# A chunked delta rule with mixture of experts: the first doubling round keeps two products on two PE quadrants, DVE sums the third, and the second batch row's values sit in crossed halves

## The chip, the cores and the metric

The kernel runs on one core of one Trainium2 chip. The metric is device time in microseconds. Five engines work side by side, each on an instruction stream of its own, and wait for one another through semaphores: PE (TensorE), DVE (VectorE), ACT (ScalarE), POOL (GpSimd) and SP (SyncE, which here only issues DMAs).

## The reference, cut to what matters

Two batch rows of 1024 tokens go through a gated delta rule (32 value heads, chunks of 64 tokens), then through an expert layer. The part that the change touches is this, per head and chunk:

```
A   = -(k_beta @ k.T * decay) * strict          # 64 x 64, strictly lower
Tm  = solve_triangular(eye - A, eye)            # (1 - A)^-1
u   = Tm @ v_beta
kcd = Tm @ (k_beta * exp(gc))
for each chunk:                                 # serial in the state St
    attn  = (q @ k.T) * decay
    v_new = u - kcd @ St
    out   = (q * exp(g)) @ St + attn @ v_new
    St    = St * exp(g_last) + (k * exp(g_last - g)).T @ v_new
```

## The kernel before

`setup` normalises the input, transposes it and makes the gates. At its end SP copies columns of them from one partition layout into another (`g_col`, `beta_col`, `last_col`, 12 DMAs), then writes rows to DRAM (`g_rows`, `e_rows`), and only then does the next stage begin. `delta_rule` is the main loop. `route`, `experts` and `combine` follow and are not touched.

`delta_rule` walks 16 head pairs (two value heads `u` that share a key head) by 8 blocks of two chunks, 128 bodies in all. A body handles the serial steps `st` (two chunks) of block `n`, and at the same time prepares block `n+1` (its inverse) and block `n+2` (its projections). The batch row is `b`, the chunk in the block is `p`. Each 128-partition tile holds the two heads as two halves of 64 partitions (`u_half`). The instruction order on each engine is written out by hand in a function `body`.

PE sees the array as four quadrants of 64x64, which the partition half of the operands and the partition half of the output choose. "Diagonal" below means that both halves are the same (0 to 0, 1 to 1), "crossed" that they differ.

The inverse is made by doubling. `make_l` (DVE) writes L, `turn_u` (PE) transposes it to U by 8 products with an identity on the two diagonal quadrants, `take_u` (ACT) copies U to SBUF. Then come six rounds (`a_round`): each squares U and L (8 products each, 4 quadrants) and multiplies the running product PROD by `plus_one` = 1 + L (8 more). ACT's `take_round` copies the result to SBUF, DVE's `add_one` makes the next `plus_one`. The output of row `b=1` lands in the other half in each round, so after an odd number of rounds it is crossed and after six it is back. In round 1 PROD is `plus_one` times an identity.

With the inverse, a step of the recurrence runs as: `read_state` (PE, K times state and Q times state), `make_r` (DVE), `values` (PE, inverse times r, 4 products), `take_values` (ACT copies the result to `vt`), `attend` (PE, 4 products on the diagonal), `grow` (PE, 8 products on all quadrants), `update` (DVE). `silu` with `i = 1` (DVE) writes the values `vs` that `turn` later transposes. POOL makes per-row scales (`norms`, `scales`) and the RMS factor of the output (`rms_factor`), from sums that ACT's `core_squares` leaves.

The body on PE, with the names that the texts use: `project_out`, `gram`, `read_state`, `turn`, `project`, `turn_u`, values one (the first call of `values`), `project`, `attend`, round 1, `grow`, `turn`, `project`, round 2, `project`, round 3, `turn_core`, `read_state`, round 4, values two (the second call), `project`, `attend`, round 5, `project_out`, `grow`, `sum_squares`, `project`, `turn_core`, round 6, `project_out`.

## Time and profile before

| | us |
|---|---|
| three runs | 3360.93, 3366.95 (median), 3368.62 |
| profiled execution, its own time | 3359.45 |
| its span, first to last instruction | 3357.7 |
| PE busy, of the span | 3066.2 |
| DVE, ACT, POOL busy | 2361.8, 1953.0, 1797.2 |

Main loop and setup make up nearly all of what the change can touch. The loop runs from about 130 to 2950 us, 128 bodies long. A PE row in the timeline counts each fp32 product twice (16 rows for 8 products), and gives start and length; the lengths overlap in the pipeline, so what a group costs is the distance from its start to the start of the next group, called its slot below.

### The profile page before, as it was taken

To read this page: it belongs to the slowest core of one execution; us is meant where nothing else is said; L and a number is where in the kernel's file an instruction comes from. 1 tells how busy PE (TensorE), PEld (TensorE's weight loads), DVE (VectorE), ACT (ScalarE), POOL (GpSimd) and SP (SyncE) were. 2 spreads that over 40 slices of the span, in tenths; PEclk is the share of its full clock that TensorE was granted. 3 is DMA by queue.
4 is the path that set the end of the run, shared out by engine and by line. 5 is a ranking of instruction groups with operands and counts; after the bars stand their busy time and mean duration, and the time that the engine had idled before them with its cause. 6 is when DMAs were issued, how large, how long until landed. Compare 5 with 4: busy or idle time off the path is not lost. (4 is left out here: it accounts for less than half of the span.)

```text
span 3357.7 us, 150552 instructions
## 1 busy us (share of the span) xinstructions
PE 3066.2 (91%) x57280; PEld 2420.7 (72%) x57280; DVE 2361.8 (70%) x5828; ACT 1953.0 (58%) x5384; POOL 1797.2 (54%) x3922
## 2 busy tenths in 40 slices
PE   3499999999999999999999999999999999965791
PEld 2477777777777777777777777777777777743470
DVE  2377777777777777777777777777777777776424
ACT  2266666666666666666666666666666666652001
POOL 1255556555555556555565555655556555550363
PEclk9699999999999999999999999999999999987655
DMA  9201110011000010001010101000101010111486
GB/s 120 55 15 29 22 28 21 25 22 25 25 25 20 24 26 19 29 16 31 19 31 16 30 19 28 22 25 20 25 25 25 21 25 25 19 27 32 117 200 133
DMA packets 113591, 122.49 MB, mean 36 GB/s; under 512 B 16436, under 2 KB 105492, under 8 KB 113044
## 3 DMA queue, kind: packets, MB, share of 16 engines
q1 hardware_dynamic: 107928, 113.84, 15.3%
q0 software_dynamic: 5632, 8.26, 1.4%
q8 instruction: 16, 0.26, 0.0%
q14 instruction: 15, 0.12, 0.0%
HBM read 103.65 MB, written 17.60 MB: 36 GB/s over the span
## 5 line engine op out<-in xcount | busy, mean ns | idle before, releaser
L868 DVE SCALAR_TENSOR_TENSOR conv<-raw,conv_w,conv 128x256 f32<-128x256 f32 x1560 | 773.7, 503 | 448.2 <-ACT conv L746 411.1
L1101 POOL TENSOR_TENSOR core_ms<-core_ss,q_scale 128x2 f32<-128x2 f32 x256 | 72.7, 284 | 1032.9 <-ACT squares L799 1032.9
L503 PE MATMUL bank<-xT,w_proj 128*128 (+1 forms) x2080 | 563.7, 394 | 45.0 <-DMA w_proj<-in_w_proj 45.0
L786 ACT COPY rounds<-pair_bank 128x768 f32<-128x768 f32 x516 | 409.1, 793 | 247.1 <-PE pair_bank L582 247.1
L920 DVE TENSOR_TENSOR plus_one<-rounds,ident_half 128x256 f32<-128x256 f32 x774 | 410.8, 531 | 198.9 <-ACT rounds L786 188.7
L582 PE MATMUL pair_bank<-rounds 64*64 64x64 f32 x18576 | 457.1, 225 | 3.0 <-ACT rounds L786 3.0
L582 PEld LDWEIGHTS pair_bank<-rounds 64*64 64x64 f32 x18576 | 370.8, 134 | 111.1 <-issue 111.1
L503 PEld LDWEIGHTS bank<-xT,w_proj 128*128 128x128 f32 x2080 | 356.2, 191 | 104.1 <-issue 67.4
L773 ACT ACTIVATE vb<-bank,v_scale 128x128 f32<-128x128 f32 x516 | 161.6, 369 | 439.9 <-PE bank L534 439.9
L582 PE MATMUL pair_bank<-rounds,plus_one 64*64 64x64 f32 x10320 | 282.5, 221 | 22.8 <-DVE plus_one L920 5.3
L653 PE MATMUL bank<-w_out,gated 128*128 128x256 f32 x1024 | 285.8, 401 | 9.1
L503 PE MATMUL bank<-xT,w_z 128*128 (+1 forms) x1032 | 291.3, 405 | 0.0
L1095 POOL TENSOR_TENSOR state_d<-state,s_dec 128x512 f32<-128x512 f32 x256 | 265.5, 1037 | 13.7 <-POOL q_scale L1078 13.6
L582 PEld LDWEIGHTS pair_bank<-rounds,plus_one 64*64 64x64 f32 x10320 | 225.1, 135 | 49.8 <-issue 49.8
L1049 POOL TENSOR_TENSOR rn<-ssq,pow_half 128x8 f32<-128x8 f32 x130 | 235.4, 1810 | 34.6 <-DVE ssq L897 34.6
L805 ACT ACTIVATE core_n<-bank,core_f 128x128 f32<-128x128 f32 x512 | 160.6, 367 | 143.6 <-POOL core_f L1109 143.6
L1087 POOL TENSOR_TENSOR qg<-kkq,e_blk 128x128 f32<-128x128 f32 x516 | 242.8, 501 | 0.0
L746 ACT ACTIVATE conv<-raw,conv_w 128x256 f32<-128x256 f32 x520 | 236.1, 501 | 8.4
L1107 POOL TENSOR_TENSOR core_rs<-core_var,pow_half 128x2 f32<-128x2 f32 x256 | 197.4, 771 | 21.3
L653 PEld LDWEIGHTS bank<-w_out,gated 128*128 128x128 f32 x1024 | 173.4, 189 | 44.9 <-issue 22.9
L503 PEld LDWEIGHTS bank<-xT,w_z 128*128 128x128 f32 x1032 | 174.9, 189 | 37.4 <-issue 22.0
L742 ACT COPY raw<-bank 128x512 f32<-128x512 f32 x260 | 155.2, 597 | 64.4 <-PE bank L503 64.4
(277 smaller groups left out, 6488.3 us busy)
## 6 DMA issues: line engine op xcount, KB each, us to landing
e_blk<-e_rows SPq DMA_DIRECT2D x260, 128.0 KB, 4.0
g_blk<-g_rows SPq DMA_DIRECT2D x262, 64.0 KB, 3.4
w_gate_up<-in_w_gate_up SPq DMA_DIRECT2D x64, 192.0 KB, 3.5
w_proj<-in_w_proj SPq DMA_DIRECT2D x17, 512.0 KB, 4.0
table<-zeros_wide SPq DMA_DIRECT2D x32, 264.0 KB, 9.6
part<-table SPq DMA_DIRECT2D x32, 256.0 KB, 10.5
w_down<-in_w_down SPq DMA_DIRECT2D x32, 192.0 KB, 4.3
w_z<-in_w_proj SPq DMA_DIRECT2D x17, 256.0 KB, 3.0
```

The source lines that it names most:

```text
L503: mm = te.matmul(bank[bk][:, place * 2 * BLK:(place + 1) * 2 * BLK], w, k.xT[:, kt, bass.ds(rr * 2, 2)].rearrange("p c b i -> p b c i"), s ...
L582: return te.matmul(rounds_out[u_half(o), b, p, out], left(b, p, u_half(h)), right(b, p, u_half(h)), start=True, stop=True)
L653: mm = te.matmul(bank[2][:, 0:H], gated[:, u].rearrange("p b i -> p (b i)"), w_out[:, u], start=(u == 0), stop=(u == 1))
L746: a.activation(conv[:, t], raw[:, t, :, 0:BLK], ACT.Copy, scale=conv_w[:, t, 0:1]).then_inc(s["tap_in"], 1)
L773: mm = a.activation(vb[:, 2 * q + p, b], bank[2][:, (2 + b) * P:(3 + b) * P], ACT.Copy, scale=v_scale[:, p, b:b + 1])
L786: a.copy(rounds[:, i % 2].rearrange("p b s w x -> p b (s w x)"), pair_bank[:, :, 0:6 * C]).then_inc(s["ul_out"], 1)
L868: v.scalar_tensor_tensor(out=conv[:, t], in0=raw[:, t, :, w:w + BLK], scalar=conv_w[:, t, w:w + 1], in1=conv[:, t], op0=ALU.mult, op1=ALU. ...
L920: v.tensor_tensor(plus_one[:].rearrange("p b s x -> p (b s) x"), rounds[:, i % 2, :, :, L_].rearrange("p b s x -> p (b s) x"), k.ident_hal ...
L1049: g.tensor_tensor(rn[:].rearrange("p k s b -> p (k s b)"), ssq[:].rearrange("p k s b -> p (k s b)"), k.pow_half[:], ALU.pow).then_inc(s["r ...
L1087: mm = g.tensor_tensor(qg[:, 2 * q + p, b], twice(kkq[:, q, b, p, 2]), e_blk[:, :, b, p * C:(p + 1) * C], ALU.mult)
L1095: g.tensor_tensor(f(state_d), f(state), s_dec[:, slot].rearrange("p b u -> p (b u)").unsqueeze(2).broadcast_to([P, 2 * B, D]), ALU.mult).t ...
L1107: g.tensor_tensor(core_rs[:], core_var[:], k.pow_half[:, 0:B], ALU.pow).then_inc(s["f_steps"], 1)
```

## The change

Round 1 becomes `first_round`: 16 products (U and L), all on the diagonal quadrants, and no PROD. DVE makes PROD of round 1 as U + 1 in `first_product`, and the `add_one` ahead of round 1 is gone. `take_round(m, 1)` copies U and L alone (512 elements a partition where it was 768). As there is one crossing less, rounds 2 to 6 leave row `b=1` crossed at the end. So `inv`, `r` and the values and scales that go into them are made crossed for `b=1`, and `values` crosses back: its four products now fall on four quadrants, and its output is spread over two PSUM banks. `silu` writes `vs` in four instructions of 128 elements instead of two of 256. In `setup`, eight more column DMAs (`g_crossed`, `beta_crossed`) stand ahead of the row DMAs on SP's queue.

```diff
@@ setup
+            for src, dst in ((g_hc, g_crossed), (beta_hc, beta_crossed)):
+                for u in range(2):
+                    for b in range(B):
+                        sp.dma_start(dst[u_half((u + b) % 2), b], src[u_half(b), u].rearrange("p j c -> p (j c)")).then_inc(s["cols_in"], 16)
...
-            v.tensor_scalar(to(k.half_beta), beta_col[:], 0.5, None, ALU.mult)
+            v.tensor_scalar(to(k.half_beta), beta_crossed[:], 0.5, None, ALU.mult)
...
-            v.tensor_tensor(to(k.minus_beta_eg), to(k.minus_beta), eg_col[:], ALU.mult)
+            v.scalar_tensor_tensor(out=to(k.minus_beta_eg), in0=beta_crossed[:], scalar=-1.0, in1=eg_col[:], op0=ALU.mult, op1=ALU.mult)
@@ delta_rule
+        last_banks = ctx.enter_context(nc.psum_tensor("last_banks", [P, 2, 512], F32))
+        bank[6], bank[7] = last_banks[:, 0], last_banks[:, 1]
-        values_out = bank[7][:, 0:B * D].rearrange("p (b d) -> p b d", b=B)
+        values_out = last_banks[:].rearrange("p o x -> p (o x)")[:, B * D:2 * B * D + B * D].rearrange("p (b x) -> p b x", b=B)[:, :, 0:D]
@@ PE
+            def first_round(m):
+                this = in_register(pe, m + 1)
+                ready()
+                pe.wait_ge(s["u_out"], this)
+                for out, left, right in ((U_, L_, U_), (L_, U_, L_)):
+                    for b in range(B):
+                        for p in range(2):
+                            for u in range(2):
+                                h = u_half(u)
+                                mm = te.matmul(rounds_out[h, b, p, out], rounds[h, 0, b, p, left], rounds[h, 0, b, p, right], start=True, stop=True)
+                mm.then_inc(s["squared"], 1)
@@ a_round
-                        h = (u + (i - 1) * b) % 2
+                        h = (u + i * b) % 2
...
+                if i == 2:
+                    pe.wait_ge(s["p1_ready"], this)
                 pe.wait_ge(s["one_added"], ones)
-                mm = product(PROD, plus, (lambda b, p, h: k.ident_half[h]) if i == 1 else at(PROD))
+                mm = product(PROD, lambda b, p, h: plus_one[h, b, p], at(PROD))
@@ read_state
-                        mm = te.matmul(bank[6][u_half(u), b * D:(b + 1) * D], kkq[:, slot // 2, b, slot % 2, 0], state[:, b, u], start=True, stop=True)
+                        mm = te.matmul(bank[6][u_half((u + b) % 2), b * D:(b + 1) * D], kkq[:, slot // 2, b, slot % 2, 0], state[:, b, u], start=True, stop=True)
@@ values
-                tiles(B, lambda b, h: te.matmul(values_out[h, b], inv[h, slot, b], r[h, b],
-                                                start=False, stop=True, skip_group_check=True)).then_inc(s["vt_done"], 1)
+                for u, b in ((0, 0), (1, 1), (1, 0), (0, 1)):
+                    h = u_half((u + b) % 2)
+                    mm = te.matmul(values_out[u_half(u), b], inv[h, slot, b], r[h, b], start=(b == 0), stop=True, skip_group_check=True)
+                mm.then_inc(s["vt_done"], 1)
@@ ACT, take_round
+                if i == 1:
+                    a.copy(rounds[:, 1, :, :, U_:PROD], rounds_out[:, :, :, U_:PROD]).then_inc(s["ul_out"], 1)
@@ DVE, silu
-                        mm = v.scalar_tensor_tensor(out=vs[:].rearrange("p b s u i -> p (b s) u i")[:, :, u], in0=by_step(th[:, V_ + u]), scalar=1.0,
-                                                    in1=by_step(conv[:, V_ + u]), op0=ALU.add, op1=ALU.mult)
+                        for b in range(B):
+                            of = lambda t: t[:, b].rearrange("p (s i) -> p s i", s=2)
+                            mm = v.scalar_tensor_tensor(out=vs[:, b, :, (u + b) % 2], in0=of(th[:, V_ + u]), scalar=1.0,
+                                                        in1=of(conv[:, V_ + u]), op0=ALU.add, op1=ALU.mult)
@@ DVE
+            def first_product(m):
+                dve.wait_ge(s["u_out"], m + 1)
+                v.tensor_tensor(rounds[:, 1, :, :, PROD].rearrange("p b s x -> p (b s) x"), rounds[:, 0, :, :, U_].rearrange("p b s x -> p (b s) x"),
+                                k.ident_half[:].unsqueeze(1).broadcast_to([P, 2 * B, C]), ALU.add).then_inc(s["p1_ready"], 1)
@@ DVE, body
                 make_r(st, slot)
-                add_one(m, 0)
+                first_product(m)
                 convolve(n + 2, 0)
```

PE's stream around round 1, first before the change. `pair_bank<-ident,rounds` is `turn_u`, `bank<-r,inv` is `values`, `bank<-vt,attnT` is `attend`, `bank<-vt,kdec` is `grow`; the counts are products.

```order
L564 MATMUL pair_bank<-ident,rounds 64x64 x8
L615 MATMUL bank<-r,inv 64x128 x4
L503 MATMUL bank<-xT,w_proj 128x256 x2
L623 MATMUL bank<-vt,attnT 64x128 x4
L67 ISA
L582 MATMUL pair_bank<-rounds 64x64 x16
L582 MATMUL pair_bank<-ident_half,plus_one 64x64 x8
L67 ISA
L636 MATMUL bank<-vt,kdec 64x128 x8
```

The same place in the changed kernel.

```order
L574 MATMUL pair_bank<-ident,rounds 64x64 x8
L638 MATMUL last_banks<-r,inv 64x128 x4
L513 MATMUL bank<-xT,w_proj 128x256 x2
L646 MATMUL last_banks<-vt,attnT 64x128 x4
L587 MATMUL pair_bank<-rounds 64x64 x16
L67 ISA
L659 MATMUL bank<-vt,kdec 64x128
L659 MATMUL last_banks<-vt,kdec 64x128
```

The 8 products of `ident_half,plus_one` are gone, and nothing is moved; which quadrants the other products use is not in these rows.

DVE's stream across the end of a body and the start of the next, before the change: `vs` is `silu`, `y_sum` is `add_y`, `zs` is `silu_z`, `inv` is `take_inverse`, the `rounds` rows are `make_l`, `conv` is `convolve`.

```order
L885 SCALAR_TENSOR_TENSOR vs<-th,conv 128x4x64 [waits turned,conv_tanhed]
L885 SCALAR_TENSOR_TENSOR vs<-th,conv 128x4x64
L956 ISA [waits y_projected]
L956 TENSOR_TENSOR y_sum<-bank,y_sum 128x256
L891 SCALAR_TENSOR_TENSOR zs<-thz,bank 128x512 [waits z_tanhed]
L925 COPY inv<-pair_bank 128x2x2x64 [waits inverted]
L907 SCALAR_TENSOR_TENSOR rounds<-bank,l_scale,dec 128x64 [waits decayed,cols_ready,grammed]
L907 SCALAR_TENSOR_TENSOR rounds<-bank,l_scale,dec 128x64 x3
L910 TENSOR_TENSOR attnT<-bank,dec 128x256
L931 SCALAR_TENSOR_TENSOR r<-bank,ks_scale,vb 128x128
L920 TENSOR_TENSOR plus_one<-rounds,ident_half 128x256 [waits l_ready]
L868 SCALAR_TENSOR_TENSOR conv<-raw,conv_w,conv 128x256 [waits tap_in]
```

The same stretch in the changed kernel.

```order
L912 SCALAR_TENSOR_TENSOR vs<-th,conv 128x2x64 [waits turned,conv_tanhed]
L912 SCALAR_TENSOR_TENSOR vs<-th,conv 128x2x64 x3
L985 ISA [waits y_projected]
L985 TENSOR_TENSOR y_sum<-bank,y_sum 128x256
L918 SCALAR_TENSOR_TENSOR zs<-thz,bank 128x512 [waits z_tanhed]
L954 COPY inv<-pair_bank 128x2x2x64 [waits inverted]
L934 SCALAR_TENSOR_TENSOR rounds<-bank,l_scale,dec 128x64 [waits decayed,cols_ready,grammed]
L934 SCALAR_TENSOR_TENSOR rounds<-bank,l_scale,dec 128x64 x3
L937 TENSOR_TENSOR attnT<-bank,dec 128x256
L960 SCALAR_TENSOR_TENSOR r<-last_banks,ks_scale,vb 128x128
L943 TENSOR_TENSOR rounds<-rounds,ident_half 128x4x64 [waits u_out]
L893 SCALAR_TENSOR_TENSOR conv<-raw,conv_w,conv 128x256 [waits tap_in]
```

Two `vs` instructions became four, and where `plus_one` waited for DVE's own `l_ready`, the sum now waits for ACT's `u_out`.

## Rows read from the trace of the kernel before

**Rows 1.** Windows view of the loop: window, length, busy us by engine, PEclk, DMA, GB/s.

```profile
300.00:2900.00 2600.00, 2575.44 (x51257) 2053.10 (x51257) 1957.57 (x5040) 1704.87 (x4702) 1498.91 (x3400) 1.00 0.10 24
```

**Rows 2.** PE timeline, project_out to grow: start us, length us, line, names, rows merged.

```profile
1505.90 1.10 PE L653 MATMUL bank<-w_out,gated 128*128 128x256 f32 x4
...
1510.31 0.68 PE L564 MATMUL pair_bank<-ident,rounds 64*64 64x64 f32 x16
1510.82 0.61 PE L615 MATMUL bank<-r,inv 64*64 64x128 f32 x8
1511.36 1.13 PE L503 MATMUL bank<-xT,w_proj 128*128 x4
1512.42 0.54 PE L623 MATMUL bank<-vt,attnT 64*64 64x128 f32 x5
...
1513.67 0.67 PE L636 MATMUL bank<-vt,kdec 64*64 64x128 f32 x16
1514.27 0.33 PE L533 MATMUL bank<-ident,kkq 128*128 128x128 f32 x1
```

**Rows 3.** PE timeline, a later round of the same body.

```profile
1515.72 0.69 PE L582 MATMUL pair_bank<-rounds 64*64 64x64 f32 x32
1516.24 0.41 PE L582 MATMUL pair_bank<-rounds,plus_one 64*64 64x64 f32 x16
```

**Rows 4.** PE timeline, the end of round 4, values two, and the body's end.

```profile
1520.43 0.41 PE L582 MATMUL pair_bank<-rounds,plus_one 64*64 64x64 f32 x16
1520.66 0.61 PE L615 MATMUL bank<-r,inv 64*64 64x128 f32 x8
1521.20 1.13 PE L503 MATMUL bank<-xT,w_z 128*128 x4
...
1526.97 0.38 PE L646 MATMUL bank<-ident,core_n 128*128 128x128 f32 x2
1527.48 0.46 PE L582 MATMUL pair_bank<-rounds,plus_one 64*64 64x64 f32 x16
1528.02 1.10 PE L653 MATMUL bank<-w_out,gated 128*128 128x256 f32 x4
```

**Rows 5.** ACT timeline: `take_round(m, 4)` and what it waited for.

```profile
1520.91 0.80 ACT L786 COPY rounds<-pair_bank 128x768 f32<-128x768 f32 x1 [0.83 <-PE pair_bank L582]
```

**Rows 6.** POOL timeline from rms_factor to the last of the scales.

```profile
1524.00 0.19 POOL L1101 TENSOR_TENSOR core_ms<-core_ss,q_scale 128x2 f32<-128x2 f32 x1 [6.85 <-ACT squares L799]
...
1527.02 1.81 POOL L1049 TENSOR_TENSOR rn<-ssq,pow_half 128x8 f32<-128x8 f32 x1
1528.91 0.35 POOL L1052 TENSOR_TENSOR rn<-rn 128x4 f32<-128x4 f32 x1
...
1530.74 0.20 POOL L1078 TENSOR_TENSOR q_scale<-q_scale 128x4 f32<-128x4 f32 x1
```

**Rows 7.** DVE timeline of the same stretch.

```profile
1526.33 1.00 DVE L920 TENSOR_TENSOR plus_one<-rounds,ident_half 128x256 f32<-128x256 f32 x1
...
1528.45 0.75 DVE L885 SCALAR_TENSOR_TENSOR vs<-th,conv 128x256 f32<-128x256 f32 x2
1529.28 0.42 DVE L956 TENSOR_TENSOR y_sum<-bank,y_sum 128x256 f32 x1
...
1531.04 0.86 DVE L907 SCALAR_TENSOR_TENSOR rounds<-bank,l_scale,dec 128x64 f32<-128x64 f32 x4 [0.40 <-issue]
...
1532.14 0.60 DVE L931 SCALAR_TENSOR_TENSOR r<-bank,ks_scale,vb 128x128 f32<-128x128 f32 x2
```

**Rows 8.** DVE timeline, one body earlier: what stands behind `add_one(m, 0)`.

```profile
1510.55 0.52 DVE L920 TENSOR_TENSOR plus_one<-rounds,ident_half 128x256 f32<-128x256 f32 x1
1513.68 1.64 DVE L868 SCALAR_TENSOR_TENSOR conv<-raw,conv_w,conv 128x256 f32<-128x256 f32 x3 [2.62 <-ACT conv L746]
```

**Rows 9.** ACT timeline: take_u and round 1's copy.

```profile
1511.74 0.38 ACT L781 COPY rounds<-pair_bank 128x256 f32<-128x256 f32 x1
```

**Rows 10.** Timeline of setup's end: the last column DMAs on SP's queue.

```profile
96.00 2.51 SPq L184 DMA_DIRECT2D last_col<-last_hc  x4
```

More of the change, by code:

```diff
@@ L304, in _ @@
             a.activation(eT[:], gT[:], ACT.Exp).then_inc(s["rows_exp"], 1)
-            act.wait_ge(s["cols_in"], 16 * 12)
-            a.activation(eg_col[:], g_col[:], ACT.Exp).then_inc(s["col_exp"], 1)
+            act.wait_ge(s["cols_in"], 16 * 20)
+            a.activation(eg_col[:], g_crossed[:], ACT.Exp).then_inc(s["col_exp"], 1)
             act.wait_ge(s["col_step"], 2)
@@ L347, in sb @@
             return ctx.enter_context(nc.sbuf_tensor(name, shape, dt))
-        bank = [None if i in (4, 5) else ctx.enter_context(nc.psum_tensor(f"bank{i}", [P, 512], F32)) for i in range(8)]
+        bank = [None if i in (4, 5, 6, 7) else ctx.enter_context(nc.psum_tensor(f"bank{i}", [P, 512], F32)) for i in range(8)]
         pair_bank = ctx.enter_context(nc.psum_tensor("pair_bank", [P, 2, 512], F32))
-        values_out = bank[7][:, 0:B * D].rearrange("p (b d) -> p b d", b=B)
+        last_banks = ctx.enter_context(nc.psum_tensor("last_banks", [P, 2, 512], F32))
+        bank[6], bank[7] = last_banks[:, 0], last_banks[:, 1]
+        values_out = last_banks[:].rearrange("p o x -> p (o x)")[:, B * D:2 * B * D + B * D].rearrange("p (b x) -> p b x", b=B)[:, :, 0:D]
         core_out = bank[7][:, B * D:].rearrange("p (b d) -> p b d", b=B)
@@ L411, in delta_rule @@
             conv_steps kqv_ready z_ready ssq_out l_ready attn_ready p_out r_ready s_updated gated_out y_added
-            hist_done kq_squared rn_ready diffed dec_args qg_ready cols_ready q_steps one_added
+            hist_done kq_squared rn_ready diffed dec_args qg_ready cols_ready q_steps one_added p1_ready
             s_decayed f_steps f_ready""")
@@ L565, in turn_u @@
                 mm.then_inc(s["u_turned"], 1)
+            def first_round(m):
[9 more added lines that the diff above has]
+                mm.then_inc(s["squared"], 1)
             def a_round(m, i):
                 w = (i - 1) % 2
-                this, before, ones = (in_register(pe, x) for x in (m + 1, 5 * m + i - 1, 6 * m + i))
+                this, before, ones = (in_register(pe, x) for x in (m + 1, 5 * m + i - 1, 5 * m + i - 1))
                 ready()
-                if i == 1:
-                    pe.wait_ge(s["u_out"], this)
-                else:
-                    pe.wait_ge(s["ul_out"], before)
+                pe.wait_ge(s["ul_out"], before)
                 def product(out, left, right):
                     def one(b, p, u):
-                        h = (u + (i - 1) * b) % 2
+                        h = (u + i * b) % 2
                         o = (h + b) % 2
@@ L590, in a_round @@
                 ready()
+                if i == 2:
+                    pe.wait_ge(s["p1_ready"], this)
                 pe.wait_ge(s["one_added"], ones)
-                plus = lambda b, p, h: plus_one[h, b, p]
-                mm = product(PROD, plus, (lambda b, p, h: k.ident_half[h]) if i == 1 else at(PROD))
+                mm = product(PROD, lambda b, p, h: plus_one[h, b, p], at(PROD))
                 mm.then_inc(s["squared" if i < 6 else "inverted"], 1)
@@ L793, in take_values @@
                 act.wait_ge(s["vt_done"], st + 1)
-                a.copy(vt[:].rearrange("p b d -> p (b d)"), bank[7][:, 0:B * D]).then_inc(s["vt_out"], 1)
+                a.copy(vt[:], values_out).then_inc(s["vt_out"], 1)
             def core_squares(st):
@@ L968, in _ @@
             make_l(0, 0)
-            add_one(0, 0)
+            first_product(0)
             for t in range(4):
```

14 lines of the change are left out of this document (6 added, 8 removed).

## The prediction

> **What bounds the kernel now.** I read three views. First the windows view of the loop, from 300 to 2900 us [rows 1]: PE is busy 2575.44 of 2600 us at a granted clock of 1.00, DVE 1957.57, ACT 1704.87, POOL 1498.91. So PE looks like the bound, but its rows overlap in the pipeline and hide short waits. Then the timelines, where I take slots (start to next group's start). `project_out` starts at 1505.90 and again at 1528.02 [rows 2, 4]: a body lasts 22.12 us, and 128 of them make 2831 us. 0.05 us a body are 6.4 us in all.
>
> Third, I looked for the places where PE does wait. There are two. Round 6 starts at 1527.48, and `plus_one` on DVE has ended at 1526.33 + 1.00 = 1527.33 [rows 4, 7]. 0.15 us is what this trace shows from the end of a DVE row to the PE group that waits for it, so round 6 waits for DVE. Values one is the other: r ends on DVE at 1532.14 + 0.60 = 1532.74 [rows 7], plus 0.15 is 1532.89, and PE starts values one at 1510.82 + 22.12 = 1532.94 [rows 2]. The slack is 0.05 us.
>
> What sets the time of r? Going back on the rows: `make_l` starts at 1531.04 after 0.40 us of idle time, and POOL's last scale, for which it waits, ended at 1530.94 [rows 6, 7]. POOL's chain runs without a real pause from `core_ms` at 1524.00, which waited for ACT [rows 6]. ACT's in-order work begins with the copy of round 4 at 1520.91, which had waited 0.83 us for PE's round 4 [rows 5]. So there is a chain **from the end of round 4, over ACT, POOL and DVE, to values one of the next body**, and PE's own road between these two points is longer by 0.05 us only. The loop's period is this chain plus PE's stretch from values one to the end of round 4. The reader is to see two stretches: in the one (values one to round 4, 1510.82 to 1520.66) PE is alone the bound, in the other (round 4 to values one) a cut on PE gives 0.05 us and no more.
>
> **The change part by part.** I cost PE by depth in a quadrant. Rounds: 32 rows of four quadrants, 8 deep, take 0.52 us, so 0.065 for a 64-column row [rows 3]. `turn_u`: 16 rows on two quadrants, also 8 deep, take 0.51 [rows 2]. So the depth in one quadrant counts, not the number of products. `values`: 8 rows of 128 columns, 4 deep on two quadrants, 0.54 us; `grow`: 16 rows, 4 deep on four, 0.60 us [rows 2].
>
> 1. *Values one*, 4 deep before, 2 deep after. 0.54 is some 0.43 of streaming (0.107 a row, as four of them and a drain of 0.11 give 0.54) and the drain: 0.32 after, a gain of 0.22. By `grow`'s 0.60 a four-quadrant row is nearer 0.12, which gives 0.60 - 0.24 = 0.36 and a gain of 0.18. I take 0.20. The bounds are 0 (the crossed products don't overlap) and 0.27 (half of 0.54).
>
> 2. *Attend and round 1*. From 1512.42 to 1513.67 it is 1.25 us [rows 2]. On a diagonal quadrant that is 4 rows of attend and 12 of the round: 0.43 + 12 x 0.065 = 1.21, which agrees within 0.04, as the crossed products run beside attend. After, the diagonal holds all 16 products of the round, 16 rows deep: 0.43 + 16 x 0.065 = 1.47, and 0.04 more, 1.51. The loss is 0.26 us. The crossed part of `grow` may start beside the round's tail and give 0 to 0.06 back (`grow` 0.60 against 0.54). I take a loss of 0.24.
>
> 3. *`read_state` crossed*: the same depth in each column half, only the order is 0, 1, 1, 0. I take 0; as the upper bound 0.13, a quarter of the 0.54 us slot of the four products of `values`, if the third queues behind the second.
>
> 4. *Values two* (0.54 us, 1520.66 to 1521.20 [rows 4]) gains the same 0.20, but it lies in the other stretch: PE reaches `turn_core` 0.2 us sooner, then round 6 and values one wait for DVE as before. It gives the slack, 0.05.
>
> 5. *DVE*. `first_product` waits for `u_out`, ACT's copy of 1511.74 + 0.38 [rows 9]. Queued behind it is `convolve`, which starts at 1513.68 after 2.62 us of idle time for ACT [rows 8]; its 0.5 us fit into that. Without this cover it would cost 0.5. `silu`: two of 256 elements took 0.75. `make_l` does four of 64 in 0.86 (0.195 apart), r two of 128 in 0.60 (0.26 apart) [rows 7]; four of 128 take 0.8 to 1.1, so 0.1 to 0.3 us more. Behind it `y_sum` starts at 1529.28 with 0.08 us of idle time, and `make_l` had 0.40 us of it [rows 7]: DVE's queue hides 0.48. Cost 0 on the path, 0.3 if the 0.40 were gone.
>
> 6. *ACT*: round 1's copy is shorter by a third of its elements, with PE's round 2 waiting for a projection; 0.
>
> 7. *Setup*: four column DMAs hold SP's queue for 2.51 us [rows 10], and the row DMAs, the loop's start behind them, come after. Eight more: 5.0 us, once. Between 4 and 6.
>
> Sum a body: -0.20 + 0.24 - 0.05 = -0.01, with the pieces' bounds -0.10 to +0.10. Over 128 bodies -1.3 us (-13 to +13), plus 5.0: **+3.7 us**. Against the profiled execution's own 3359.45 us that is 3363.2. That execution lies 7.5 us below the median of the three runs, 3366.95 (they span 3360.93 to 3368.62), so I carry the difference over to the median: 3366.95 + 3.7 = 3370.7, and put 3371. What this kernel's measurement can tell is 0.2%, 6.7 us.
>
> The contention of POOL and DVE is the place where I weigh a page. The row: POOL's second `rn` step, 4 elements, took 0.35 us while `vs` ran [rows 6, 7], others of 4 elements (`q_scale`) 0.20; and `plus_one` of 256 elements took 1.00 where the one after r took 0.52 [rows 7, 8]. The Trainium skill, SBUF — State Buffer, in its part on the shared port pair, says that DVE with two SBUF inputs and GpSimd lock each other out for a whole instruction. By that rule four short `vs` instructions hold the pair in shorter pieces, but till later, so the sum could go either way by one such piece, which is the second rival.
>
> **The rivals.**
>
> *The PE gains arrive* (ends faster). If r's chain were not what values one waits for (for instance because POOL's steps start earlier when PE does), the 0.20 of values two would count in full: -0.01 + 0.05 - 0.20 = -0.16 a body, -20.5 + 5 = -15 us, 3352. For it: the busy share of PE, 99% [rows 1]. Against it: the two starts 0.15 us after a DVE row's end. It decides from 0.1 us of chain that comes forward. Chance 0.17.
>
> *POOL is held longer by the four `vs`* (ends slower). `rn`'s last step starts at 1528.91, within `vs` (1528.45 to 1529.20). If it waits for the end of all four, 0.13 to 0.3 us later, all that follows in the chain moves, `make_l` with it, and values one by as much: 0.15 x 128 = 19, with the forecast's 4 is +23, 3390. For it: the 0.35 against 0.20. Against it: 0.05 us of slack, and a lock that may change hands between two short instructions. It decides from 0.03 us. Chance 0.18.
>
> *Crossing doesn't overlap the products of `values`* (slower). The order is row halves 0, 0, 1, 1. The gain of 0.20 is gone: +0.19 a body, 24 + 5 = +29, 3396. The rounds speak against it, 32 rows on four quadrants in 0.52 us [rows 3]. The Trainium skill, TensorE: Matmul & The Clock Gate, in its part on packing small matmuls, says that a weight load overlaps matmuls in flight only when its row group differs; by that rule the second of two neighbours in one row half would wait, which is this rival. Chance 0.07.
>
> *The forecast*: the two PE terms cancel and setup remains. Chance 0.58, its own range 3359 to 3383.
>
> **How the numbers follow.** From 3352 to 3390 only the tails and most of the third rival are left out; the bounds of the PE pieces give -13 to +13 about the forecast. I leave off one in ten at each end: 3353 to 3391. Faster by over 0.2% (below 3360.2): 0.13 of the first rival and 0.08 of the forecast's lower end, 0.21. Slower by over 0.2% (above 3373.7): 0.17 + 0.07 of the rivals and 0.17 of the forecast, 0.41. Within: 0.38.
>
> **What would show it.** In the profile after: values one and two with slots of 0.32 to 0.36 (steps 1 and 4); attend to `grow` 1.5 (step 2); `read_state`'s first slot unchanged at about 0.5; round 6 still 0.15 behind `plus_one`, and a pause ahead of it that has grown by 0.2 (step 4); values one 0.15 behind r; `convolve` with about 2 us of idle time ahead of it (step 5); `make_l` with idle time left; eight more SP rows of 0.63 us; a period between 22.0 and 22.2 us. The prediction is wrong if the period falls below 21.95 with r's chain shorter than 12.2 us from the copy of round 4 to values one, or rises above 22.25 by a later `cols_ready`.

## The result, and the profile after

The changed kernel takes 3352.75 us (median of 15 executions, 3345.14 to 3357.32) where the kernel before, beside it, takes 3366.27 (15 executions, 3357.14 to 3368.8). The ratio is 0.9964, with an interval of 0.9955 to 0.9973: 13.5 us or 0.4% faster. The forecast was 3371.

The first view is the windows view of the same stretch of the loop as [rows 1]. PE's busy time (the first number behind the comma) has hardly moved, so it doesn't tell where the gain lies.

```profile
300.00:2900.00 2600.00, 2567.79 (x49742) 2034.44 (x49741) 2007.37 (x5310) 1701.32 (x4732) 1500.05 (x3426) 1.00 0.10 24
```

The PE timeline of one body in the changed kernel answers to [rows 2] and [rows 4]. `last_banks<-r,inv` is `values`, `vt,attnT` is `attend`, `vt,kdec` is `grow`.

```profile
1503.86 0.68 PE L574 MATMUL pair_bank<-ident,rounds 64*64 64x64 f32 x16
1504.39 0.45 PE L638 MATMUL last_banks<-r,inv 64*64 64x128 f32 x8
1504.77 1.13 PE L513 MATMUL bank<-xT,w_proj 128*128 x4
1505.84 0.65 PE L646 MATMUL last_banks<-vt,attnT 64*64 64x128 f32 x8
1506.32 1.04 PE L587 MATMUL pair_bank<-rounds 64*64 64x64 f32 x30
1507.15 0.32 PE L659 MATMUL bank<-vt,kdec 64*64 64x128 f32 x1
...
1507.79 0.33 PE L543 MATMUL bank<-ident,kkq 128*128 128x128 f32 x1
...
1514.18 0.40 PE L638 MATMUL last_banks<-r,inv 64*64 64x128 f32 x8
1514.51 1.13 PE L513 MATMUL bank<-xT,w_z 128*128 x4
...
1520.30 0.43 PE L669 MATMUL bank<-ident,core_n 128*128 128x128 f32 x2
1521.00 0.46 PE L602 MATMUL pair_bank<-rounds,plus_one 64*64 64x64 f32 x16 [0.27 <-DVE plus_one L949]
1521.40 1.12 PE L676 MATMUL bank<-w_out,gated 128*128 128x256 f32 x4
...
1526.37 0.45 PE L638 MATMUL last_banks<-r,inv 64*64 64x128 f32 x8
1526.75 0.48 PE L513 MATMUL bank<-xT,w_proj 128*128 x1
```

Read the starts, not the lengths. Values one now has a slot of 1504.77 - 1504.39 = 0.38 us and values two one of 0.33, both 0.54 before. From `attend` to `turn`, round 1 and `grow` between them, it is 1507.79 - 1505.84 = 1.95 us, where it was 1514.27 - 1512.42 = 1.85 [rows 2]. The pause ahead of round 6 has grown: its slot after `turn_core` is 0.70, before 0.51 [rows 4].

The body falls into the two stretches of the prediction. From the start of values one to the start of values two it was 1520.66 - 1510.82 = 9.84 us [rows 2, 4] and is 1514.18 - 1504.39 = 9.79: 0.16 shorter in the slot of values one, 0.11 longer in the rest (9.41 instead of 9.30). From the start of values two to the start of the next values one it was 1532.94 - 1520.66 = 12.28 and is 1526.37 - 1514.18 = 12.19, so 0.09 shorter. That makes -0.14 a body.

The same distances in the mean over 127 bodies of each trace, with "turn_u and values one" as one piece, since the rows of the two can mix:

| piece, start to start, us | before | changed | `pad_two` | `after_both_early` |
|---|---|---|---|---|
| `turn_u` and values one | 1.051 | 0.920 | 0.833 | 0.832 |
| `attend` to `turn` (round 1, `grow`) | 1.863 | 1.955 | 1.955 | 1.955 |
| values two | 0.542 | 0.336 | 0.549 | 0.334 |
| from there to `turn_core` | 5.764 | 5.787 | 5.765 | 5.833 |
| `turn_core` to `project_out` (round 6) | 1.052 | 1.103 | 1.051 | 1.079 |
| `project_out` to `turn_u` | 4.400 | 4.423 | 4.400 | 4.400 |

All bodies together: from the second start of `turn_core` in the first body to that in the last, 127 bodies on, the mean is 22.124 us before (177.44 to 2987.22) and 21.975 after (179.78 to 2970.64). Below, "period" is this mean, worked out in the same way for each kernel (for `round_longer` over 125 bodies).

Three other engines in the same body of the changed kernel. First ACT's copy of round 4, as in [rows 5]; then POOL's first and last step from there, as in [rows 6]; then DVE, as in [rows 7] and [rows 8].

```profile
1514.42 0.80 ACT L811 COPY rounds<-pair_bank 128x768 f32<-128x768 f32 x1 [0.83 <-PE pair_bank L602]
```

```profile
1517.52 0.19 POOL L1130 TENSOR_TENSOR core_ms<-core_ss,q_scale 128x2 f32<-128x2 f32 x1 [7.15 <-ACT squares L824]
...
1524.26 0.20 POOL L1107 TENSOR_TENSOR q_scale<-q_scale 128x4 f32<-128x4 f32 x1
```

```profile
1519.85 1.00 DVE L949 TENSOR_TENSOR plus_one<-rounds,ident_half 128x256 f32<-128x256 f32 x1
...
1521.84 0.89 DVE L912 SCALAR_TENSOR_TENSOR vs<-th,conv 128x128 f32<-128x128 f32 x4
...
1524.56 0.86 DVE L934 SCALAR_TENSOR_TENSOR rounds<-bank,l_scale,dec 128x64 f32<-128x64 f32 x4 [0.52 <-issue]
...
1525.66 0.60 DVE L960 SCALAR_TENSOR_TENSOR r<-last_banks,ks_scale,vb 128x128 f32<-128x128 f32 x2
```

From the copy of round 4 to the end of r it is 1526.26 - 1514.42 = 11.84 us. It was 1532.74 - 1520.91 = 11.83. The chain is as long as before. What changed is how close PE follows it: values one starts 0.11 us behind r's end, where it was 1532.94 - 1532.74 = 0.20. So before, PE's own road was the longer one by 0.09 us, and now PE waits for r. PE's road isn't free of DVE either: `project_out` needs `gated`, which DVE makes from the output of `turn_core`, and that piece takes 1.05 us before and 1.10 now.

Setup's end on SP's queue has the eight new DMAs, and `g_rows` starts at 103.54.

```profile
95.80 2.51 SPq L186 DMA_DIRECT2D last_col<-last_hc  x4
98.36 2.51 SPq L190 DMA_DIRECT2D g_crossed<-g_hc  x4
100.91 2.51 SPq L190 DMA_DIRECT2D beta_crossed<-beta_hc  x4
103.54 1.37 SPq L196 DMA_DIRECT2D g_rows<-gT  x2
```

The loop gives 127 x 0.149 = 18.9 us. Its first point lies at 176.7 to 178.4 us in the four kernels of this study without the eight DMAs (mean 177.3) and at 179.8 to 184.2 in the ten with them (mean 182.15), so 4.8 us later. -18.9 + 4.8 = -14.1 us, and the medians show -13.5. From the last `turn_core` to the end of the span, which lies almost wholly in stages that no kernel here touches, the fourteen profiled executions took between 369 and 380 us; with that scatter spans (3357.7 and 3349.4) are a poor measure here, and periods a good one.

### The profile page after: what moved, and what is told of

Its sections match the earlier page's. It is cut to its first block and busy times, and to the rows that moved or that the text cites. A ratio compares the mean times of both kernels' runs of the same rounds, so it can differ in the third digit from the quotient of the medians.

```text
span 3349.4 us, 146435 instructions
## 1 busy us (share of the span) xinstructions
PE 3045.1 (91%) x55216; PEld 2391.8 (71%) x55216; DVE 2403.3 (72%) x6088; ACT 1937.5 (58%) x5384; POOL 1786.6 (53%) x3922
## 5 line engine op out<-in xcount | busy, mean ns | idle before, releaser
L1130 POOL TENSOR_TENSOR core_ms<-core_ss,q_scale 128x2 f32<-128x2 f32 x256 | 60.5, 237 | 1025.0 <-ACT squares L824 1025.0
L949 DVE TENSOR_TENSOR plus_one<-rounds,ident_half 128x256 f32<-128x256 f32 x645 | 347.8, 539 | 202.4 <-ACT rounds L811 192.2
L811 ACT COPY rounds<-pair_bank 128x768 f32<-128x768 f32 x387 | 308.9, 798 | 269.3 <-PE pair_bank L602 269.3
L602 PEld LDWEIGHTS pair_bank<-rounds 64*64 64x64 f32 x14448 | 283.2, 134 | 110.6 <-issue 110.6
L602 PE MATMUL pair_bank<-rounds 64*64 64x64 f32 x14448 | 351.6, 225 | 3.0 <-ACT rounds L811 3.0
L830 ACT ACTIVATE core_n<-last_banks,core_f 128x128 f32<-128x128 f32 x512 | 160.7, 367 | 143.9 <-POOL core_f L1138 143.9
L1116 POOL TENSOR_TENSOR qg<-kkq,e_blk 128x128 f32<-128x128 f32 x516 | 219.0, 456 | 0.0
L943 DVE TENSOR_TENSOR rounds<-rounds,ident_half 128x256 f32<-128x256 f32 x129 | 82.4, 639 | 165.9 <-ACT rounds L804 165.9
```

The costliest lines, as they stand in the source:

```text
L602: return te.matmul(rounds_out[u_half(o), b, p, out], left(b, p, u_half(h)), right(b, p, u_half(h)), start=True, stop=True)
L811: a.copy(rounds[:, i % 2].rearrange("p b s w x -> p b (s w x)"), pair_bank[:, :, 0:6 * C]).then_inc(s["ul_out"], 1)
L949: v.tensor_tensor(plus_one[:].rearrange("p b s x -> p (b s) x"), rounds[:, i % 2, :, :, L_].rearrange("p b s x -> p (b s) x"), k.ident_hal ...
L1116: mm = g.tensor_tensor(qg[:, 2 * q + p, b], twice(kkq[:, q, b, p, 2]), e_blk[:, :, b, p * C:(p + 1) * C], ALU.mult)
```

## The experiments

All times are medians; ratio and interval are to the kernel before, run beside each.

| kernel | us | ratio, interval | period, us |
|---|---|---|---|
| before | 3366.27 | 1 | 22.124 |
| changed | 3352.75 | 0.9964, 0.9955 to 0.9973 | 21.975 |
| `pad_one` | 3380.71 | 1.0049, 1.0036 to 1.0063 | 22.195 |
| `pad_two` | 3356.37 | 0.9973, 0.9961 to 0.9984 | 22.000 |
| `pad_two_double` | 3385.94 | 1.0058, 1.0043 to 1.0072 | 22.220 |
| `setup_only` | 3369.45 | 1.0016, 1.0007 to 1.0025 | 22.123 |
| `dve_product` | 3351.73 | 0.9953, 0.9940 to 0.9966 | 22.001 |
| `round_longer` | 3412.30 | 1.0135, 1.0120 to 1.0150 | 22.437 |
| `silu_split` | 3358.25 | 0.9989, 0.9980 to 0.9999 | 22.124 |
| `both_gains` | 3369.83 | 1.0014, 1.0004 to 1.0025 | 22.132 |
| `after_early` | 3352.55 | 0.9963, 0.9949 to 0.9976 | 21.998 |
| `after_both_early` | 3340.50 | 0.9924, 0.9910 to 0.9937 | 21.883 |
| `before_both_early` | 3365.25 | 0.9997, 0.9988 to 1.0006 | 22.119 |
| `dve_code` | 3379.56 | 1.0052, 1.0038 to 1.0066 | 22.174 |

### Which of the two `values` pays: pad_one, pad_two, pad_two_double

The rival "the PE gains arrive" gave 3352, and that is the time measured. So the first question is whether its mechanism is the right one. Four products more in one call of `values`, on the same quadrants, put its slot back to what it was. Their result goes to free parts of two banks and is not used.

```diff
 def values(st, n, slot, pads=0):
     ...
+    spare = (bank[6][:, 3 * D:], bank[7][:, D:2 * D])
+    for _ in range(pads):
+        for u, b in ((0, 0), (1, 1), (1, 0), (0, 1)):
+            h = u_half((u + b) % 2)
+            te.matmul(spare[b][u_half(u)], inv[h, slot, b], r[h, b], start=(b == 0), stop=True, skip_group_check=True)
     for u, b in ((0, 0), (1, 1), (1, 0), (0, 1)):
```

`pad_one` has `pads=1` in the first call:

> The changed kernel with four more products of the same shape (128 columns, four quadrants) in values one, into an unused corner of the same banks. Theory: values one lies in the stretch where PE alone is the bound, so the whole slot of the four counts: 0.20 to 0.27 us a body, 26 to 35 us in all, that is 12 to 22 us above the kernel before. Rival (the chain over ACT, POOL and DVE closes somewhere else, so that values one has cover): less than 10 us above the changed kernel.

`pad_two` has it in the second:

> The changed kernel with the same four products more in values two. Theory: the pause ahead of round 6 (0.70 us from turn_core to round 6, where 0.36 are needed) swallows 0.2 to 0.27 us, so the time is that of the changed kernel within 4 us, and the pause ahead of round 6 shrinks by the slot. Rival (the gain of values two reached the loop's period and makes the result): 26 to 35 us more than the changed kernel.

`pad_two_double` has `pads=2` in the second:

> The changed kernel with eight more products in values two, 0.43 to 0.5 us. Theory: the pause of 0.34 us is used up, what is over counts: 0.1 to 0.16 us a body, 12 to 20 us above the changed kernel, near the kernel before. Rival: 55 to 64 us above the changed kernel.

PE timeline of `pad_two` at values two and at the end of the body:

```profile
1518.88 0.40 PE L640 MATMUL last_banks<-r,inv 64*64 64x128 f32 x8
1519.11 0.40 PE L643 MATMUL last_banks<-r,inv 64*64 64x128 f32 x8
1519.43 1.13 PE L513 MATMUL bank<-xT,w_z 128*128 x4
...
1525.20 0.38 PE L674 MATMUL bank<-ident,core_n 128*128 128x128 f32 x2
1525.71 0.46 PE L602 MATMUL pair_bank<-rounds,plus_one 64*64 64x64 f32 x16
1526.25 1.10 PE L681 MATMUL bank<-w_out,gated 128*128 128x256 f32 x4
```

Values two is 0.55 us long again, the row of round 6 shows no wait any more, and its slot after `turn_core` is 0.51, as before the change. The period rose by 0.025 us alone. The same 0.22 us in values one raised it by 0.220, in full: 28 us of time. The second pad in values two (slot 0.77) costs 0.220 more. So the stretch with values two has some 0.20 us of cover in the changed kernel, and behind it everything counts. `pad_two` came out as expected. `pad_two_double` didn't: 12 to 20 us above the changed kernel were expected and 33 measured, as the whole pause ahead of round 6 (0.34 us) had been taken for cover and only 0.20 of it was. Step 4 said of values two that its cut stays hidden, and the rival, by which it counts in full, is refuted: its time was met, its reason wasn't.

The table of pieces says more. With values two as long as before the change, `pad_two` is still 22.124 - 22.000 = 0.124 us a body faster. `turn_u` and values one take 0.833 us there, 0.22 less than before, where the changed kernel has 0.92, because it waits for r. So values one is worth more than its slot of 0.38 shows, and values two, taken by itself, 0.025.

### The rate of round 1: round_longer

The changed kernel's U products are issued twice, on the same operands and into the same place.

```diff
-                for out, left, right in ((U_, L_, U_), (L_, U_, L_)):
+                for out, left, right in ((U_, L_, U_), (U_, L_, U_), (L_, U_, L_)):
```

> The changed kernel, its first round with the eight products of U made twice, on the two diagonal quadrants (8 rows more in each). At the 0.065 us a row that the prediction used: 0.52 us a body, 67 us above the changed kernel, about 3419. If a row on two quadrants streams faster than on four, at the 0.058 that the changed kernel's round 1 suggests: 0.46 us, 59 us, about 3411.

PE timeline, to be read against 1505.84, 1506.32 and 1507.79 of the changed kernel:

```profile
1515.51 0.66 PE L646 MATMUL last_banks<-vt,attnT 64*64 64x128 f32 x8
1516.00 1.51 PE L587 MATMUL pair_bank<-rounds 64*64 64x64 f32 x46
...
1517.93 0.33 PE L543 MATMUL bank<-ident,kkq 128*128 128x128 f32 x1
```

`attend` to `turn` is 2.42 us and was 1.95: 0.47 for 8 rows more in each diagonal quadrant. By the period it is 22.437 - 21.975 = 0.462, or 0.0577 a row. The prediction took 0.065 for each. The times agree: 3412.3 - 3352.75 = 59.6 us, 0.46 a body.

### Setup and silu by themselves: setup_only, silu_split

The kernel before with the eight DMAs, whose result is not used, and with waits for them:

```diff
+            for src, dst in ((g_hc, g_crossed), (beta_hc, beta_crossed)):
+                for u in range(2):
+                    for b in range(B):
+                        sp.dma_start(dst[u_half((u + b) % 2), b], src[u_half(b), u].rearrange("p j c -> p (j c)")).then_inc(s["cols_in"], 16)
...
-dve.wait_ge(s["cols_in"], 16 * 12)
+dve.wait_ge(s["cols_in"], 16 * 20)
```

> The kernel before with the eight column DMAs added in setup (their results are not used) and nothing else. Theory: 5.0 us above the kernel before, 0.15%, the row DMAs 5.0 us later. Rival (SP's queue has cover there): no change.

It costs 4.35 us by the batch's medians (3369.45 against 3365.1), at an unchanged period. Step 7 stands, a little lower than 5.0.

The kernel before with `vs` written in four instructions, to the same places as before:

```diff
-    mm = v.scalar_tensor_tensor(out=vs[:].rearrange("p b s u i -> p (b s) u i")[:, :, u], in0=by_step(th[:, V_ + u]), ...)
+    for b in range(B):
+        of = lambda t: t[:, b].rearrange("p (s i) -> p s i", s=2)
+        mm = v.scalar_tensor_tensor(out=vs[:, b, :, u], in0=of(th[:, V_ + u]), ...)
```

> The kernel before with the four short instructions for vs in place of two, not crossed. Theory: hidden by the 0.40 us that DVE is idle ahead of make_l, within 3 us of before. Rival (they hold POOL's chain longer): 15 to 25 us slower.

The period is 22.124, that of before to the last digit, while the four instructions take 0.89 us instead of 0.75 in its DVE timeline. DVE's queue hides them, and POOL isn't held longer: the second rival falls. The median, 7 us lower where 3 had been allowed for, is no gain of the edit with such a period; the stages behind the loop scatter by as much.

### Could the PROD products be gone without the longer round: dve_product, both_gains

`dve_product` is the kernel before, with U and L of round 1 left on four quadrants, and PROD made by DVE in three crossed sums:

```diff
+            def first_product(m):
+                dve.wait_ge(s["u_out"], m + 1)
+                one = lambda out, half, b: v.tensor_tensor(rounds[out, 1, b, :, PROD], rounds[half, 0, b, :, U_], ...)
+                one(slice(0, P), slice(0, P), 0)
+                one(u_half(1), u_half(0), 1)
+                one(u_half(0), u_half(1), 1).then_inc(s["p1_ready"], 1)
```

> The kernel before with only the product of round 1 moved from PE to DVE: U and L of round 1 stay on four quadrants, six crossings as before, so the values are as before and setup too; DVE writes the sum of row b=1 into the other half in two instructions more. Theory: round 1's PROD took 0.26 us of the stretch in which PE alone is the bound, and 0.09 us of slack in the other stretch come with it: 0.35 us a body, 45 us less than before, about 3320, and attend to grow takes 1.0 us. If the chain over ACT (its copies of rounds 1 and 2) now closes, less: 3325 to 3345. Rival (only the two batch rows' crossed values give the gain, and the saved product was hidden beside other products): within 10 us of before.

The gain is about a third of what was expected. The first fence is `dve_product` on DVE, the second on PE at round 2.

```profile
1504.72 1.88 DVE L920 TENSOR_TENSOR rounds<-rounds,ident_half 128x128 f32<-128x128 f32 x3 [1.51 <-ACT rounds L783]
1506.63 1.54 DVE L872 SCALAR_TENSOR_TENSOR conv<-raw,conv_w,conv 128x256 f32<-128x256 f32 x3
1508.09 0.42 DVE L929 TENSOR_TENSOR plus_one<-rounds,ident_half 128x256 f32<-128x256 f32 x1
```

```profile
1508.02 0.69 PE L582 MATMUL pair_bank<-rounds 64*64 64x64 f32 x32
1508.66 0.46 PE L582 MATMUL pair_bank<-rounds,plus_one 64*64 64x64 f32 x16
```

PE did reach round 2 sooner: from the projection behind values one to that ahead of round 2 it is 1507.06 - 1503.92 = 3.14 us, against 1508.28 - 1504.77 = 3.51 in the changed kernel. But the three sums took 1.88 us, `convolve` followed without a gap, and `plus_one`, queued behind it, ended at 1508.51. PE's last 16 rows of round 2 started 0.15 us behind that: their distance to the first 32 is 0.64 where it was 0.52 [rows 3]. The cover of step 5, 2.62 us of idle DVE [rows 8], was used up by the three sums and by PE's earlier start. In the mean over the bodies, `attend` to `turn` fell from 1.863 to 1.586 us, as expected, and 0.11 of these 0.28 were lost in round 2. The 0.09 of slack that the expectation added didn't come: nothing was cut between values two and the next values one, and that stretch takes 12.27 us in both kernels.

`both_gains` is the changed kernel with U and L of round 1 on four quadrants, the three sums, and `inv` of row `b=1` crossed in the copy:

```diff
-                        h = (u + i * b) % 2
+                        h = (u + (i - 1) * b) % 2
...
+                v.tensor_copy(inv[:, 2 * q:2 * q + 2, 0], rounds_out[:, 0, :, PROD])
+                for h in range(2):
+                    mm = v.tensor_copy(inv[u_half(1 - h), 2 * q:2 * q + 2, 1], rounds_out[u_half(h), 1, :, PROD])
```

> The changed kernel with round 1 on four quadrants and six crossings, where the inverse is written crossed for row b=1 by DVE's last copy (three instructions for one). Theory: both terms are in the PE-bound stretch, 0.26 for the product and 0.16 for values one, with 0.09 of slack, 0.51 us a body, 65 us, and 5 us of setup back: 60 below before, about 3306. DVE's copies cost 0.4 us more where 0.52 us are idle ahead of make_l; if that cover fails, up to 0.3 us a body are lost again, 3306 to 3345.

This was a miss by over 60 us, in two parts. Of 127 bodies 112 take 21.97 us, as in the changed kernel, where some 21.61 was expected: that is over 40 us. `attend` to `turn` did fall by 0.37 us, but round 2 waits for `plus_one`, queued behind the three sums and `convolve`, as in `dve_product`, and takes 0.79 instead of 0.52 in the mean; PE also waits for r as before. PE timeline:

```profile
1497.83 0.69 PE L599 MATMUL pair_bank<-rounds 64*64 64x64 f32 x32
1498.63 0.46 PE L599 MATMUL pair_bank<-rounds,plus_one 64*64 64x64 f32 x16
```

The other 15 bodies, those at which the head pair changes, take 23.0 to 25.0, 23.36 in the mean. 15 x 1.40 = 21 us, and this is what the next kernel tests. In the first of them, three views: PE's timeline, DVE's, and the DMA view of the loop from 300 to 2900 us (packets, MB, share).

```profile
342.67 0.68 PE L574 MATMUL pair_bank<-ident,rounds 64*64 64x64 f32 x16 [1.72 <-DVE rounds L931]
```

```profile
341.67 0.86 DVE L931 SCALAR_TENSOR_TENSOR rounds<-bank,l_scale,dec 128x64 f32<-128x64 f32 x4 [2.18 <-issue]
```

```profile
q14 instruction: 77, 0.63, 0.1%
```

DVE's `make_l` stood idle for 2.18 us although POOL's last scale had ended at 339.50, and ACT's `dec` at 335.82. In every other kernel of the table but `dve_code`, that queue of instructions moves 3 packets in the same window:

```profile
q14 instruction: 3, 0.02, 0.0%
```

### The long bodies of both_gains: dve_code

`both_gains` has four DVE instructions a body more than the changed kernel. So the changed kernel got four that do nothing useful, in DVE's idle time behind `first_product`; nobody reads the tile.

```diff
                                 ...).then_inc(s["p1_ready"], 1)
+                for i in range(4):
+                    v.tensor_copy(scrap[:, i:i + 1], k.ident_half[:, i:i + 1])
```

> This is the changed kernel with four one-column copies on DVE behind first_product in every body, into a tile that nobody reads; they lie in the idle time ahead of convolve. DVE then has as many more instructions a body as the kernel both_gains had (four more than the changed kernel). In both_gains the body at every head-pair crossing was 23.36 us long instead of 21.97, its make_l stood idle for 2.18 us behind nothing that the profile shows, and the instruction queue (q14) moved 77 packets in the loop where every other kernel has 3. Theory A, the length of DVE's code: the 77 packets come back, the crossings are again 23 to 25 us, and the time is 15 x 1.4 = 21 us above the changed kernel, about 3374, ordinary bodies at 21.98. Theory B, something else in both_gains (its four-quadrant round 1 or the waits around it): 3 packets, all bodies at 21.98, and 3350 to 3358.

DVE at the first change of the head pair; the row of `q14` in the DMA view is the same to the digit as that of `both_gains`.

```profile
343.15 0.86 DVE L935 SCALAR_TENSOR_TENSOR rounds<-bank,l_scale,dec 128x64 f32<-128x64 f32 x4 [2.51 <-issue]
```

Theory A, in every number: 77 packets, 112 bodies of 21.97 us, 15 of 23.31 to 23.89 (mean 23.68), and 26.8 us more than the changed kernel, where 15 x 1.71 = 26. Four instructions on which nothing depends are enough. The kernels' text has four bodies written out in DVE's loop over head pairs. So that loop is 8 instructions longer than before the change in the changed kernel, `dve_product` and `silu_split`, and 24 longer in the two kernels that pay. In the listing of DVE's program, which isn't shown here, it is 282 instructions before the change, 290 and 306. The runs show that something gives way between 290 and 306; whether it is the length itself or the place in memory to which the longer code moves, they don't tell. The Trainium skill, Advanced Engine Details and Errata, in its part on the ISA cache, gives engines other than TensorE 32 KB for instructions, in two lines of 256. The loop paid at 306 listed ones, fewer than 512, so the trace doesn't confirm that figure as a bound on the length. It doesn't contradict it either, as a loop can begin in the middle of a line, and no trace here shows where this one begins.

### The two late chains brought forward: after_early, after_both_early, before_both_early

The first edit puts `add_one(m, 5)` ahead of `add_y` and `take_ssq`, so that `plus_one` doesn't meet POOL's `state_d`. The second lets `make_l` wait for POOL's first scale, `l_scale`, instead of its last; `make_r` then waits for the last.

```diff
+                add_one(m, 5)
                 add_y(st, 2 * rr)
                 take_ssq(n + 2)
-                add_one(m, 5)
...
-                g.tensor_tensor(l_scale[:], rn2[:], col(k.minus_beta), ALU.mult)
+                g.tensor_tensor(l_scale[:], rn2[:], col(k.minus_beta), ALU.mult).then_inc(s["l_scaled"], 1)
...
-                dve.wait_ge(s["cols_ready"], m + 1)
+                dve.wait_ge(s["l_scaled"], m + 1)
```

`after_early` is the changed kernel with the first edit:

> The changed kernel with DVE's last add_one put ahead of add_y and take_ssq. Theory: plus_one then runs before POOL's state_d locks it out and ends some 0.9 us sooner, so PE's pause ahead of round 6 (0.34 us) goes; but values one also waits for r, whose chain over POOL is as long as before, so the period gains 0 to 0.05 us (0 to 6 us), or loses up to 0.3 us a body if POOL's state_d or rn start later behind DVE (up to 38 us slower). Rival (round 6 alone sets the stretch): 0.34 us a body, 40 us faster than the changed kernel.

PE timeline:

```profile
1523.61 0.41 PE L669 MATMUL bank<-ident,core_n 128*128 128x128 f32 x2
1523.95 0.46 PE L602 MATMUL pair_bank<-rounds,plus_one 64*64 64x64 f32 x16
1524.68 1.10 PE L676 MATMUL bank<-w_out,gated 128*128 128x256 f32 x4 [0.28 <-DVE gated L977]
```

Round 6 starts at once, the pause moves on to `project_out`, which waits for `gated`, and r is as late as before. The period is 21.998 and not better than 21.975: the wait of round 6 alone is no bound.

`after_both_early` has both edits, and so has `before_both_early`, on the kernel before:

> The same, and make_l waits for l_scale alone (a semaphore of its own) in place of POOL's last scale, 1.1 us later. Theory: both chains that hold values one are shorter, so PE's own road through this stretch is the bound, and the gain of values two counts at last: 0.2 to 0.35 us a body below the changed kernel, 25 to 45 us, about 3310 to 3328. Rival (something else holds the period at 21.98): no gain.

> The kernel before with the same two edits. Theory: its own pauses (0.15 us ahead of round 6, 0.16 ahead of project_out) go, up to 0.3 us a body, 38 us; and the changed kernel with these edits is ahead of it by the whole sum of the PE terms, 0.16 + 0.21 - 0.11 = 0.26 us a body, 33 us less the 5 us of setup, 28, where without them it is ahead by 13. If values two stays hidden even then, the distance stays at 13.

`after_both_early` on DVE, then on PE:

```profile
1519.89 0.85 DVE L934 SCALAR_TENSOR_TENSOR rounds<-bank,l_scale,dec 128x64 f32<-128x64 f32 x4
...
1520.99 0.60 DVE L961 SCALAR_TENSOR_TENSOR r<-last_banks,ks_scale,vb 128x128 f32<-128x128 f32 x2
```

```profile
1517.36 1.10 PE L676 MATMUL bank<-w_out,gated 128*128 128x256 f32 x4 [0.28 <-DVE gated L978]
...
1522.16 0.22 PE L574 MATMUL pair_bank<-ident,rounds 64*64 64x64 f32 x1
1522.17 0.32 PE L638 MATMUL last_banks<-r,inv 64*64 64x128 f32 x1
```

`make_l` no longer waits, r ends at 1521.59 and PE runs into values one without a gap, the rows of `turn_u` and `values` mixed. The period falls by 0.092 to 21.883, and the time by 12 us to 3340.5, the fastest kernel here. That is less than the 25 to 45 us expected. `turn_u` and values one together fell from 0.92 to 0.83 us, but `project_out` now waits for `gated`, so that `turn_core` to `project_out` is 1.08 us where 1.10 was, and `turn_core` itself comes 0.05 us later behind values two.

On the kernel before the same edits bring nothing (22.119 against 22.124; up to 0.3 us had been expected). The pause ahead of round 6 is gone (0.31 us behind `turn_core`, where it was 0.52), but `project_out`, which needs `gated`, comes 1.05 us behind `turn_core` as before, so the pause only moved. And r, which is earlier now, wasn't what PE waited for there. PE timeline of `before_both_early`:

```profile
1526.03 0.38 PE L646 MATMUL bank<-ident,core_n 128*128 128x128 f32 x2
...
1527.08 1.10 PE L653 MATMUL bank<-w_out,gated 128*128 128x256 f32 x4 [0.28 <-DVE gated L949]
```

So the edits are worth something only behind the change. Between the two kernels with both edits lie 0.236 us a body and 24.8 us; without them 0.149 and 13.5. The 0.087 more is part of what the late r had hidden: of the 0.21 us that values two gave up, `pad_two` showed 0.025 to count without the edits.

## Why the prediction was wrong

**The step that failed is step 2**, attend and round 1: "The loss is 0.26 us ... I take a loss of 0.24." The loss is 0.09 to 0.11 (1.955 against 1.863 in the mean; 9.41 against 9.30 in one body). The mechanism, that the depth in the diagonal quadrants sets the time, was right; the size was not. 0.13 to 0.15 us too much, 128 times, is 17 to 19 us, and without it the forecast of 3371 becomes 3352 to 3354, beside 3352.75 measured. The cause is in the main the rate: 16 x (0.065 - 0.0577) = 0.12. 0.065 us a row was read from rounds that keep four quadrants busy, 32 rows in 0.52 us [rows 3], that is one row every 16 ns whatever the quadrant. Round 1 uses two quadrants now, and there a row takes 0.0577 us: `round_longer` shows it (0.462 for 8), and 0.43 + 16 x 0.0577 + 0.60 for `grow` is 1.95, the distance in the trace. `grow` starts 1.31 us behind `attend`, 0.04 before 0.43 + 16 x 0.0577 would have it, and is itself 0.04 longer, so the "0 to 0.06 back" of the prediction gave nothing. For `attend` to `grow` 1.5 had been forecast. `turn_u`, which seemed to confirm the 0.065 (8 deep in 0.51), is one short group, and 8 x 0.0577 leaves 0.05 of its slot over; what that is was not tested.

**Step 1**, values one: -0.20 taken, -0.16 measured (slot 0.38) where r is late, and -0.22 together with `turn_u` where it isn't (`pad_two`). `pad_one` shows that the place counts in full.

**Step 3**, `read_state` crossed: 0 taken. Its first slot is still 0.49, and nothing is left over in the sum.

**Step 4**, values two: -0.05 taken. The stretch in which it lies became 0.08 to 0.09 shorter. The picture of two stretches holds, shown by `pad_two` and `pad_two_double`. The slack was read 0.04 too small, because 0.15 us was used as the distance from DVE's end to PE's start. From r to values one it is 0.11; from `plus_one` to round 6 it is still 0.15 (1520.85 to 1521.00). Steps 1 and 4 together were -0.25 and came out as -0.24 to -0.25; how they share it depends on which is taken first: -0.16 and -0.08 by the trace of the changed kernel, -0.22 and -0.025 by `pad_two`.

**Step 5**: `silu` in four instructions costs no time in the period (`silu_split`), and `make_l` kept 0.52 us of idle time. `convolve` kept its cover as well, as the DVE timeline of the changed kernel shows: 1.29 us of idle time ahead of `first_product` and 0.82 behind it, 2.11 together, where "about 2" was forecast.

```profile
1505.58 0.70 DVE L943 TENSOR_TENSOR rounds<-rounds,ident_half 128x256 f32<-128x256 f32 x1 [1.29 <-ACT rounds L804]
...
1507.10 1.77 DVE L893 SCALAR_TENSOR_TENSOR conv<-raw,conv_w,conv 128x256 f32<-128x256 f32 x3 [0.82 <-ACT conv L769]
```

**Step 6**, ACT: 0 taken, and 0 it is. Round 2 begins as long behind `turn` as before, 1.45 us in the mean, so the shorter copy of round 1 changed nothing.

**Step 7**: +5.0 taken, 4.35 by `setup_only`. The loop's first point is 4.8 us later in the mean over the kernels, which agrees.

The sum: -0.15 a body rather than -0.01, and some 4.5 us rather than 5 outside the loop. Of the 0.14 between them nearly all is step 2; what steps 1 and 4 missed cancels.

**The signs.** Two of the signs by which the prediction wanted to be judged don't work. The period, 21.975, lies below the forecast 22.0 to 22.2 and above the 21.95 that was to refute it. And the chain from the copy of round 4 to values one, which was to be shorter than 12.2 us for that, was 1532.94 - 1520.91 = 12.03 before the change already (11.95 after).

**The rivals.** "The PE gains arrive" hit the time for a wrong reason: it came to -0.16 a body by a loss of 0.24 in round 1, which is 0.09 to 0.11, and by the whole 0.20 of values two, which `pad_two` refutes. Who had bet on it would have been right by luck. "POOL is held longer" is refuted by `silu_split`, and by POOL's chain from `core_ms` to the last scale, 6.94 us long before and after. "Crossing doesn't overlap the products of `values`" is refuted by the slots of 0.38 and 0.33. Here the rule of the Trainium skill, TensorE: Matmul & The Clock Gate, in its part on packing small matmuls, as the prediction applied it, doesn't agree with the trace: if the second of two neighbours in one row half waited, the slots would have stayed near 0.54.

## What to carry to other kernels

A price per row read where four quadrants are busy isn't the price on two: take it from a group of the same length and the same quadrants, or measure it, when two terms of a sum nearly cancel. Find the stretches between which the late chain runs, and ask of each cut in which it lies: 0.22 us put back in the one place cost all of it (`pad_one`), and in the other only 0.025 (`pad_two`), as long as the late chain stood beside it. A pause that goes at one group can come back at the next, so judge it by the distance over both (`before_both_early`). And before an engine gets more instructions in a loop, look at the instruction queue in the trace: four short instructions a body turned a gain into a loss.

## What the runs showed of the hardware

- 64x64 products in fp32: a row of 64 columns takes 0.0577 us on each of two diagonal quadrants (0.462 us for 8 rows more in each, `round_longer`: 29 ns a row over both) and 0.065 on each of four (32 rows in 0.52 us, [rows 3]: 16 ns a row over all). So here four quadrants are 1.8 times as fast as two, not twice.
- `values`, 4 products of 128 columns, has a slot of 0.54 us on two diagonal quadrants and of 0.38 and 0.33 on four.
- A DVE loop 16 instructions longer (306 against 290 in the listing) brings some 5 packets of the instruction queue, 8 KB each, at every change of the head pair, and a pause of DVE that costs 1.4 to 1.7 us each time. Bodies between them are untouched.
- Three DVE sums of 128 elements took 1.88 us in `dve_product`, while POOL ran `g_diff` and `dec_arg` until 1506.45, and 1.02 us at 344.66 in `both_gains`, where POOL was done at 344.94.
